# Attention denominators from sums of four tiles, and a later place for two fillings with zeros

**Profiler page.** How to read it: one execution, slowest core, us unless ns; L and a number is a source line. 1 busy time by engine, 2 the same in 40 slices (tenths; PEclk the granted TensorE clock), 3 DMA queues, 4 the chain that set the end, 5 groups by cost and what they waited for, 6 DMA issues and landing times.

```text
span 888.2 us, 13848 instructions
## 1 busy us (share of the span) xinstructions
PE 786.7 (89%) x4602; PEld 462.0 (52%) x4602; DVE 619.1 (70%) x1627; ACT 505.7 (57%) x863; POOL 396.7 (45%) x442
## 2 busy tenths in 40 slices
PE   5899999999999998884968996789999999999986
PEld 2354444444454333574958875445555555554554
DVE  5878678687787878661213758888778787787555
ACT  3336666666656655342614644556777776776672
POOL 3406776667665753533050176581662231310121
PEclk9969999999999989996987997999999999999998
DMA  9300000000000000211221102000000000000001
GB/s 349 143 0 1 1 1 1 1 1 1 1 1 1 1 0 21 90 45 51 69 63 34 45 29 80 25 25 1 1 1 1 1 1 1 1 1 1 1 1 48
DMA packets 14539, 25.35 MB, mean 29 GB/s; under 512 B 3174, under 2 KB 9192, under 8 KB 14344
## 3 DMA queue, kind: packets, MB, share of 16 engines
q1 hardware_dynamic: 11798, 18.85, 6.1%
q0 software_dynamic: 2048, 4.20, 1.5%
q10 hardware_dynamic: 626, 1.43, 0.5%
HBM read 15.03 MB, written 9.44 MB: 28 GB/s over the span
## 4 chain that ended last, share of the span: by engine, by line
PE 56%; DVE 21%; issue 8%; POOL 8%; ACT 5%; DMA 1%; another core or an unknown queue 0%; ACTq 0%; SPq 0%; POOLq 0%; DVEq 0%
PE ps L1642 6%; PE ps L1313 6%; PE ps L1727 6%; PE ps L1321 5%; PE ps L1288 5%; DVE ps L2502 3%; PE ps L1707 3%; PE ps L1613 3%; PE ps L1329 3%; DVE mx_part L2505 3%; DVE mx_part L2018 3%; PE ps L1277 2%; DVE cT L2041 2%; ACT pt L882 2%; PE ps L1605 2%
## 5 line engine op out<-in xcount | busy, mean ns | idle before, releaser
L2018 DVE TENSOR_REDUCE mx_part<-ps 128x1 f32<-128x512 f32 x256 | 163.5, 682 | 60.2 <-PE ps L1288 59.5
L1085 ACT ACTIVATE pt<-ps 128x1024 f32<-128x1024 f32 (+1 forms) x160 | 149.7, 938 | 71.3 <-PE ps L1707 68.0
L882 ACT ACTIVATE pt<-ps 128x512 f32<-128x512 f32 x256 | 140.9, 596 | 73.3 <-PE ps L1313 67.2
L1642 PE MATMUL ps<-rounded 128*128 128x128 f32 (+2 forms) x352 | 125.0, 389 | 14.3 <-DVE mx_part L2502 5.8
L2502 DVE CUSTOM_DVE_ANT_0 ps<-ps,wm 128x128 f32<-128x128 f32 (+3 forms) x256 | 119.6, 517 | 21.1 <-PE ps L1642 17.2
L1313 PE MATMUL ps<-rounded 100*128 100x512 f32 x256 | 122.3, 491 | 10.5 <-ACT pt L882 9.2
L834 ACT ACTIVATE rounded<-ps 128x512 fp32r<-128x512 f32 (+3 forms) x160 | 94.4, 592 | 57.0 <-PE ps L1277 19.5
L720 POOL TENSOR_SCALAR_AFFINE_SELECT pt<-pt 128x512 f32<-128x512 f32 x64 | 40.1, 638 | 189.8 <-ACT pt L1085 189.6
L1707 PE MATMUL ps<-rounded 128*128 128x512 f32 (+2 forms) x352 | 116.2, 370 | 1.8 <-issue 1.8
L1288 PE MATMUL ps<-rounded 98*128 98x512 f32 x256 | 104.0, 427 | 3.7 <-DVE mx_part L2018 3.0
L2505 DVE TENSOR_REDUCE mx_part<-ps 128x1 f32<-128x512 f32 x128 | 82.3, 686 | 26.7 <-PE ps L1642 26.4
(11 more groups left out here) (305 smaller groups left out, 1302.6 us busy)
## 6 DMA issues: line engine op xcount, KB each, us to landing
wm<-in_wm SPq DMA_DIRECT2D x1, 4896.0 KB, 15.9
to_experts<-kstage SPq DMA_DIRECT2D x6, 512.0 KB, 4.7
of_experts<-pt SPq DMA_DIRECT2D x12, 256.0 KB, 2.0
kstage<-to_experts SPq DMA_DIRECT2D x10, 256.0 KB, 2.6
wm<-in_experts SPq DMA_DIRECT2D x1, 1540.0 KB, 7.4
x<-in_x SPq DMA_DIRECT2D x4, 256.0 KB, 5.9
out<-x SPq DMA_DIRECT2D x4, 256.0 KB, 2.3
early<-in_wo ACTq DMA_DIRECT2D x1, 512.0 KB
```

The source lines that it names most:

```text
L882: nc.scalar.activation(pt0(k, i), ps[:, ST0_BANKS[i % 2], :], ACT.Exp, scale=SCALE0).then_inc(exp_done, 1)
L1085: nc.scalar.activation(pt[:, 4 * (t % 2) + 2 * g:4 * (t % 2) + 2 * g + 2, 0:w], ps[:, ST1_BANKS[2 * g]:ST1_BANKS[2 * g] + 2, 0:w], ACT.Exp ...
L1642: ins = mm(bank[:, o:o + w], queries1(u, i), keys[:, 0:w], start=(o == 0), stop=(o == parts[-1][1]))
L2018: v.tensor_reduce(mx_part[u % 2][:, o:o + 1], ps[:, max_bank(u, n), :], AX_X, ALU.max).then_inc(max_done, 1)
```

**Timings so far.**

- time, median of 3 runs: 891.12 us (883.58 to 891.45)
- profiled execution: 890.07 us, span of the core 888.2 us
- mean granted TensorE clock: 0.954 of full speed
- busy: TensorE / VectorE / ScalarE / Pool: 786.7 / 619.1 / 505.7 / 396.7 us
- chain that ended last: TensorE 56%, VectorE 21%, issue 8%, Pool 8%, ScalarE 5%

**Reference program.**

```python
# first attention: B = 2, s = 1024, 8 heads, latent width 32, rotary width 32
c_q  = h_t @ W_DQ + b_DQ
c_kv = h_t @ W_DKV + b_DKV
q = concatenate([c_q @ W_UQ + b_UQ, c_q @ W_QR + b_QR])      # per head
k = concatenate([c_kv @ W_UK + b_UK, h_t @ W_KR + b_KR])
v = c_kv @ W_UV + b_UV
attn = softmax(q @ k.T * scale)                              # over all 1024 keys
o = attn @ v @ W_O + b_O
# ... residual, layer norm, eight experts of which two per token, residual, layer norm ...
# second attention: 16 heads of width 8, causal
attn = softmax(where(causal, rope(q) @ rope(k).T * scale, min))
```

**Modification.** In every unit of the first attention but the last, VectorE adds the sums of the first two pairs to one sum of four tiles (`quad_sum`, in the sixth step, between the maxima). TensorE multiplies this sum with ones in the eighth step; the third and fourth pair follow in the first and second step of the next unit. A unit so has three groups of denominator matmuls in place of four. The two buffers of pair sums change roles: the second and third pair share one, the first and fourth the other, and Pool waits for `quad_sum` before it writes the third pair and for the quad's matmuls before it writes the fourth. The row maxima of the last three steps are spread as 2, 5, 5 in place of 4, 4, 4. The last unit keeps its four groups.

At the start of the second attention Pool's zeros for one key stack wait for the first split of the maxima, the zeros for the other stack move behind the third mask, and the gathers of rows for two tiles move ahead of the first mask.

```diff
@@ -122,8 +122,8 @@
             slots[k].append((u + 1, n))
             n += 1
     assert n == NMX0
-    for k in range(5, TS):
-        slots[k] = [(u + 2, 4 * (k - 5) + i) for i in range(4)]
+    for k, n, w in ((5, 0, 2), (6, 2, 5), (7, 7, 5)):
+        slots[k] = [(u + 2, n + i) for i in range(w)]
     return [[p if p and p[0] < U0 else None for p in row] + [None] * (5 - len(row)) for row in slots]
 
 
@@ -133,7 +133,11 @@
 Z0_FIRST = 2
 Z0_AT = {1: (1, 3), 3: (2, 0), 4: (2, 1)}
 TURN0_AT = {(5, 1): 0, (6, 0): 1, (6, 1): 2, (7, 0): 3}
-DEN0_AT = {3: 0, 5: 1, 7: 2}
+DEN0_AT = [{3: 0, 5: 1, 7: 2} if u == U0 - 1 else {7: 1} for u in range(U0)]
+N_DEN = [NPAIR if u == U0 - 1 else NPAIR - 1 for u in range(U0)]
+DEN_END = [sum(N_DEN[:u + 1]) for u in range(U0)]
+DEN_UPTO = [[DEN_END[u] - NPAIR + j + 1 for j in range(NPAIR)] for u in range(U0)]
+QUAD0_AT = 5
 
 
 
@@ -370,7 +374,7 @@
         prep_mm, prep_done = sem("prep_mm"), sem("prep_done")
         cq_mm, cq_hi, cq_lo, kv_mm, kv_done, ckv_mm, ckv_done = map(
             sem, ("cq_mm", "cq_hi", "cq_lo", "kv_mm", "kv_done", "ckv_mm", "ckv_done"))
-        cq_copied, ctx_T, rden_ok, pair_add, den_mm, bias_add = map(sem, ("rden_ok", "cq_copied", "ctx_T", "pair_add", "den_mm", "bias_add"))
+        cq_copied, ctx_T, rden_ok, pair_add, quad_add, den_mm, bias_add = map(sem, ("rden_ok", "cq_copied", "ctx_T", "pair_add", "quad_add", "den_mm", "bias_add"))
         v_copied, ctx1_T, ctx1_turn = map(sem, ("v_copied", "ctx1_T", "ctx1_turn"))
         v_ones = sem("v_ones")
         z_mm, z_hi, z_lo, mx_neg_ok, mx_ok, mx1_ok = map(sem, ("z_mm", "z_hi", "z_lo", "mx_neg_ok", "mx_ok", "mx1_ok"))
@@ -419,7 +423,8 @@
             return pt[:, HQ * (k % 2) + i, :]
 
         def sums(u, j):
-            return pair_sum[j % 2 + (2 if u >= SUMS_MOVE else 0)]
+            i = (u + (j % 2 if u == U0 - 1 else j in (1, 2))) % 2
+            return pair_sum[i + (2 if u >= SUMS_MOVE else 0)]
 
         def half_rows(u, c):
             r0 = HP * DC * ((c + u) % 2)
@@ -576,11 +581,14 @@
                 copy_cq(1, 0, hf)
 
             def pair_adds(u, j):
-                G = u * NPAIR + j
                 for i in range(HQ):
                     pool.wait_ge(exp_done, (u * TS + 2 * j + 1) * HQ + i + 1)
-                    if i == 0 and G >= 2:
-                        pool.wait_ge(den_mm, G - 1)
+                    if i == 0 and u and j < 2:
+                        pool.wait_ge(den_mm, DEN_UPTO[u - 1][j + 2])
+                    if i == 0 and j == 3:
+                        pool.wait_ge(den_mm, DEN_UPTO[u][1])
+                    if j == 2:
+                        pool.wait_ge(quad_add, u * HQ + i + 1)
                     if i == 0 and u == SUMS_MOVE and j == 0:
                         pool.wait_ge(z_mm, 4 * U0)
                     nc.gpsimd.tensor_tensor(sums(u, j)[i], pt0(0, i), pt0(1, i), ALU.add).then_inc(pair_add, 1)
@@ -664,7 +672,7 @@
             nc.gpsimd.memset(first_stack[:, 0:HG, :].bitcast(F32), 0.0).then_inc(first_zero, 1)
             scatter(1)
             pool.wait_ge(prep_mm, 4)
-            pool.wait_ge(den_mm, U0 * NPAIR)
+            pool.wait_ge(den_mm, DEN_END[U0 - 1])
             nc.gpsimd.memset(v1[:, :, :, :, DH:DH + 1], 1.0).then_inc(v_ones, 1)
             gather(0)
             gather(1)
@@ -774,12 +782,15 @@
             stage_keys(1, 1)
             stage_queries(1, 1)
             stage_values(1, 1)
+            pool.wait_ge(m1_split, 2)
             nc.gpsimd.memset(key_stack1[1].rearrange("p r n -> p (r n)").bitcast(F32), 0.0).then_inc(keys_zero[1], 1)
-            nc.gpsimd.memset(key_stack1[0][:, :, 0:CH].bitcast(F32), 0.0).then_inc(keys_zero[0], 1)
+            gather(2, range(2))
             for k in range(7):
                 mask(0, k)
-                if k < 3:
-                    gather(2, [(0,), (1,), (2, 3)][k])
+                if k == 2:
+                    nc.gpsimd.memset(key_stack1[0][:, :, 0:CH].bitcast(F32), 0.0).then_inc(keys_zero[0], 1)
+                if 1 <= k < 3:
+                    gather(2, [k + 1])
                 if k == 3:
                     stage_keys(2, 0)
                 if k >= 3:
@@ -1322,11 +1333,16 @@
                 ins.then_inc(pv_mm, 1)
 
             def denominators(u, pp, j):
-                if j == 0 and u:
+                first = 0 if u == U0 - 1 else 1
+                if j == first and u:
                     pe.wait_ge(rden_ok, 4 * u)
-                pe.wait_ge(pair_add, (u * NPAIR + j + 1) * HQ)
+                if j == 1 and u < U0 - 1:
+                    pe.wait_ge(quad_add, (u + 1) * HQ)
+                else:
+                    pe.wait_ge(pair_add, (u * NPAIR + j + 1) * HQ)
                 for i in range(HQ):
-                    ins = mm(ps[ctx_rows(pp, i), DEN_BANK, :], ones[:, 0:DC], sums(u, j)[i], start=(j == 0), stop=(j == NPAIR - 1))
+                    ins = mm(ps[ctx_rows(pp, i), DEN_BANK, :], ones[:, 0:DC], sums(u, j - first if j == first else j)[i],
+                             start=(j == first), stop=(j == NPAIR - 1))
                 ins.then_inc(den_mm, 1)
 
             def o_mms(c):
@@ -1399,10 +1415,10 @@
                         values(u, pp, k - 1)
                     elif u:
                         values(u - 1, 1 - pp, TS - 1)
-                    if k == 1 and u:
-                        denominators(u - 1, 1 - pp, NPAIR - 1)
-                    if k in DEN0_AT:
-                        denominators(u, pp, DEN0_AT[k])
+                    if k < 2 and u:
+                        denominators(u - 1, 1 - pp, NPAIR - 2 + k)
+                    if k in DEN0_AT[u]:
+                        denominators(u, pp, DEN0_AT[u][k])
                     turn(k, 0)
                     for i in range(2, HQ):
                         scores(u, pp, k, i)
@@ -2034,11 +2050,15 @@
 
             def context_rden(u, q):
                 if q == 0:
-                    dve.wait_ge(den_mm, (u + 1) * NPAIR)
+                    dve.wait_ge(den_mm, DEN_END[u])
                     if u:
                         dve.wait_ge(ctx_out, QH * u)
                 cols = slice(q * P, (q + 1) * P)
                 v.reciprocal(cT[:, 0, cols], ps[:, DEN_BANK, cols]).then_inc(rden_ok, 1)
+
+            def quad_sum(u, i):
+                dve.wait_ge(pair_add, (u * NPAIR + 1) * HQ + i + 1)
+                v.tensor_tensor(sums(u, 0)[i], sums(u, 0)[i], sums(u, 1)[i], ALU.add).then_inc(quad_add, 1)
 
             def last_sums(j):
                 u = U0 - 1
@@ -2046,7 +2066,7 @@
                     dve.wait_ge(exp_done, (u * TS + 2 * j + 1) * HQ + i + 1)
                     if i == 0:
                         dve.wait_ge(pair_add, (u * NPAIR + j) * HQ)
-                        dve.wait_ge(den_mm, u * NPAIR + j - 1)
+                        dve.wait_ge(den_mm, DEN_UPTO[u][j - 2] if j >= 2 else DEN_UPTO[u - 1][j + 2])
                     v.tensor_tensor(sums(u, j)[i], pt0(0, i), pt0(1, i), ALU.add).then_inc(pair_add, 1)
 
             def last_context(u):
@@ -2116,14 +2136,21 @@
                     split_max(u + 1)
                 z_lo_at(4)
                 for k in range(5, TS):
-                    pieces(k, 0, 1, 2, 3, 4)
+                    pieces(k, 0, 1)
+                    if u < U0 - 1 and k == QUAD0_AT:
+                        quad_sum(u, 0)
+                        quad_sum(u, 1)
+                    pieces(k, 2, 3, 4)
+                    if u < U0 - 1 and k == QUAD0_AT:
+                        quad_sum(u, 2)
+                        quad_sum(u, 3)
                     if u == U0 - 3 and k < 7:
                         second_stats(2 * (k - 5), 2 * (k - 5) + 2)
                 if u == U0 - 2:
                     second_stats(TC, TS)
                     half_var(1, 0)
                     quick_rstd(0)
-                    dve.wait_ge(den_mm, SUMS_MOVE * NPAIR - 1)
+                    dve.wait_ge(den_mm, DEN_END[SUMS_MOVE - 1])
                     for c in range(QH):
                         norm_chunk(c)
 
```

**Estimate beforehand.** The prediction took TensorE, busy 31.1 to 32.4 of each 32.5 us, to bound the first attention. Shorter denominators net 6.3 us, plus 4.2 at the split, less 0.5, gave 10 us: 881 us, between 873 and 888.

**Effect.** The edit cost 2.9% of the run time.

The changed kernel takes 915.17 us at the median of 10 runs (910.58 to 916.29), the kernel before 889.64 us in 10 runs beside it. The ratio is 1.0287 with a 95% interval of 1.025 to 1.0325: 2.9% slower, where 881 us was forecast. The profiled execution took 916.01 us (span 914.2 us).

What follows compares the result with a forecast made beforehand.

Steps and rivals of the forecast that it cites:

- The price of a sum: First attention, VectorE: a 128x512 sum takes 0.69 us at the median, four 2.8 us per unit, and still fits.
- the way to a slower kernel: First attention: sums stretched by Pool's adds hold back row maxima, TensorE stops 4.6 us per unit; 912 us; slower chance 0.06.
- 1 us was booked for all seven units: First attention: delays from sums standing together and Pool's third and fourth pairs waiting, taken off 7.3 us, leaving 6.3 net.
- The 7.3 us for seven groups of matmuls: First attention, TensorE: one denominator group of 1.04 us fewer in each of seven units saves 7.3 us.
- Pool's waits: First attention: third pair waits for VectorE's sums, fourth for eighth-step denominators; within 1 us of delays over seven units.
- The zeros behind the split: Start of second attention: VectorE's first split half drops from 4.45 to about 0.19 us, saving 4.2 us on the path.
- The 0.5 us for the moved filling: Second attention: Pool's later filling with zeros holds up VectorE, costing 0.5 us.
- The granted clock of the 5 us behind the split: Start of second attention: clock of 0.50 behind TensorE's wait may soften with a shorter wait; not counted.

**Why the prediction was wrong.**

**The main cause.** VectorE's sums of two inputs in SBUF and Pool's adds, also from SBUF, hold each other up, at a place where VectorE and Pool both have work that TensorE and ScalarE wait for. The whole change took 915.2 us, 25.5 us more than the kernel before; with its sums cut to 8 of 512 columns and all else kept it took 887.8 us. Four such sums of data that nothing needs, put into six units of the otherwise unchanged kernel, cost 44 us (934.6 against 890.4 us, 5.3%). Four maxima over one SBUF input at the same place cost 0.6%, and the same sums with Pool's adds cut to 8 columns 1.0%. The seventh of a unit's eight steps, which follows these instructions, grew from 4.3 us to 11.1 with the sums, to 5.2 with the maxima and to 5.9 with the sums beside narrow adds. The sum took 1.75 us at the median in the two kernels in which Pool's wide adds stood ready beside it, and 0.69 us beside narrow ones.

The Trainium skill, SBUF — State Buffer, section "Who interferes with whom", says that a VectorE instruction with two SBUF inputs contends with a GpSimd instruction that reads SBUF, and that `tensor_reduce` never does on this chip. By that rule, the traces agree: 1.75 against 0.69 us for the sums, 0.68 to 0.69 us in all 24 maxima.

The table shows where the time of a changed unit went. A step's length is the time between the first exponentials of two steps, in us, mean of the first six units.

| step of a unit | before | whole change, sums of 8 columns | whole change |
|---|---|---|---|
| first | 4.0 | 4.7 | 4.7 |
| fourth | 5.5 | 4.8 | 4.8 |
| sixth | 4.5 | 4.1 | 4.9 |
| seventh | 4.3 | 4.9 | 5.8 |
| eighth | 4.3 | 4.3 | 6.3 |
| all eight | 35.1 | 35.3 | 39.0 |

**The price of a sum (wrong, the step that failed).** The prediction took 0.69 us, 2.8 us per unit, from the last unit, where VectorE makes the pair sums *instead of* Pool; Pool's rows there hold no adds beside most of them. In the other seven units Pool adds for 20 of 35 us. In the changed kernel a sum took 1.25 us at the mean: of the four in a unit, the last two ran beside Pool's third pair and took 1.76 us each, and the four together took 4.7 to 5.3 us. The slowest sum of the last unit before, 2.18 us, already showed it: it ran beside adds of Pool on other data. The prediction used it only for the way to a slower kernel that it held to be unlikely. That way gave 912 us, and the closeness to 915 is luck. It had the sums take 8.7 us a unit and hold back the row maxima, so that TensorE stops 4.6 us; in fact they took 4.7 to 5.3 us, and TensorE waited only 1.0 us for maxima in the whole first attention. It also counted 7.3 us of shorter denominators as gained, which never came. The path that it named did show where the sums were longer still: TensorE waited 22.1 us for maxima between 100 and 290 us with the sums of data that nothing needs.

**What the delay sets off (wrong: 1 us was booked for all seven units).** Pool's sums of the third pair (the tiles of a unit's fifth and sixth step) took 6.2 in place of 5.0 us, and in three of six units it began 0.7 us later, for the first sum. The exponentials two steps later write where it reads; they waited 23.5 us for Pool in the kernel as a whole, 3.3 us before. That is the longer seventh step. Near its end the granted clock fell to the lower of its two levels (1.2 of 2.4 GHz); in one unit TensorE had just stood still for 0.9 us and several times for less. In the eighth step no exponential waited for Pool, but in the same unit its two groups of eight matmuls took 1.94 and 1.93 us, not 1.07 and 1.04: 1.8 us more, where this step grew by 1.9 us at the mean. So about half of the 3.9 us lost in a changed unit shows as slower matmuls. No run separates the waits from the clock; both disappear together with the wide sums (clock 1.00 over the seven units with narrow sums, 0.93 with wide ones). The seven changed units account for 27.0 of the 31.4 us. The other 4.4 us are in the last unit: its clock was 0.78, before 0.85, and VectorE's first four pair sums there took 7.0 us beside adds of Pool where they had taken 4.4.

**The 7.3 us for seven groups of matmuls (wrong).** Seven groups fewer were taken as shorter units, since TensorE showed busy for 31 of 32.5 us. (A unit is 35 us long, not 32.5 as the prediction has it.) With narrow sums the seven units took 246.4 us, no less than the 245.4 us before, and the clock was 1.00 in both. By the table, the fourth and sixth step did get shorter, by 0.7 and 0.4 us. The first, which now holds a group, got 0.7 us longer, and the seventh 0.6 us: there the exponentials wait for Pool's third pair, whose four adds take 5.0 us whatever TensorE saves, and over the kernel they waited 9.0 us for Pool where they had waited 3.3. Pool's own wait for the quad's matmuls in the eighth step, up to 3.5 us a unit, ended without an exponential waiting for Pool there. The prediction named Pool's waits and gave them too little; that a faster Pool would bring the gain wasn't tried.

**The zeros behind the split (right in kind, too small in size).** 4.2 us were booked, less 0.5 us. With this part alone the kernel took 879.0 us where the one before took 890.4 us, a ratio of 0.9897 (0.983 to 0.9964), and its trace is 4.8 us shorter from the split on. VectorE's first half of the split took 0.18 in place of 4.45 us, and TensorE waited 0.65 in place of 4.91 us for the second. The 0.5 us for the moved filling wasn't measured by itself. The granted clock of the 5 us behind the split was 1.00, where it had been 0.50; the prediction named this and didn't count it. In the whole change the stretch from the split to the end is 6.0 us shorter, though there the clock was 0.53 behind the same wait of 0.65 us. The median gained 4 to 7 us more than the trace shows; that stays unexplained.

**A rival that fell.** It says that Pool's new waits (for the sums, and for the quad's matmuls) make the loss. With a third buffer of pair sums, which loosens them in six units, the kernel took 924.4 us, 4.0% more than before, and TensorE waited 15.3 us for maxima behind the sums. Perhaps the waits had kept part of Pool's adds out of VectorE's way; that is argued, not shown.

**What to carry to other kernels.**

Price a VectorE instruction with two SBUF inputs from rows in which Pool is reading SBUF at the same moment, not from a stage in which Pool is at something else, and look at the largest duration of the row as well as at the median. If VectorE and Pool each have slack by their busy time, work moved from TensorE to VectorE can still stop both; a maximum over one input at the same place shows whether it is the load or the meeting. Fillings with zeros on Pool belong behind, not ahead of, a short VectorE instruction that a transition waits for.

**What the runs showed of the hardware.**

- Four sums on VectorE in a row take 2.5 us alone, four adds on Pool 5.0 us. Side by side each four took 6.3 us, and the eight 6.9 us from the first start to the last end. A sum beside adds took 1.75 us, near the 1.9 us of one add and one sum behind each other (1.25 + 0.62, an estimate from the fours). So the two engines seem to take turns almost instruction by instruction.
- The turns aren't always fair. That picture holds in four of the six units, in the kernel with sums of data that nothing needs and in the one with a third buffer. In the other two units of each one sum took 5.9 to 6.0 us and ended only behind all four adds, which took no longer than alone (5.0 us); the other three sums took 0.68 us each. That sum had started within a cast on Pool of 1.03 us right ahead of the adds. VectorE's split of 128x16 in the kernel before likewise started within a filling with zeros on Pool (3.51 us) and ended only behind the next one too (1.80 us), 4.45 us after its start.
- TensorE's granted clock was 0.50, the 1.2 GHz level, behind waits of 4.8 and 4.9 us. Behind a wait of 0.65 us at the same place it was 1.00 in one kernel and 0.53 in another, so one wait doesn't tell the level.
